# A graph network on one core: how edges are sorted by source, and where their records are scattered

## What was changed

- `setup` no longer waits for the 25.6 MB copy of the edge features; the stage that reads them does (`attr_copied`).
- The histogram becomes counts for blocks of 8 tiles: eight matmuls on a block give, by their overlapping output columns, the counts through each of its tiles, and one scan over all blocks gives each block's bases.
- The rank in the tile comes from a matmul of the tile's one-hot rows with themselves, a mask and a second matmul; the mask is multiplied on GpSimd. All places go to DRAM; nothing is scattered in the sort.
- The 784 scatters move: 48 into `units("d")`, 88, 72, 112 and 56 into the dense stages of the first layer (two), the second and the third, and 8 per turn (408) into the edge stage of the query-key layer, between its gathers.
- `units("s")` runs ahead of the last layer.

```diff
@@ setup
-                    eng.wait_ge(stored, 16 * (7 + n_more + 1))
+                    eng.wait_ge(stored, 16 * (7 + n_more))
...
-                                  attr_in.rearrange("(a b) d -> a (b d)", a=16)).then_inc(stored, 16)
+                                  attr_in.rearrange("(a b) d -> a (b d)", a=16)).then_inc(attr_copied, 16)
@@ sort_by_source, the counts (the one-hot tiles are made as before, and ohh is kept for all tiles)
+                            with eng.Fori(0, BLOCKS // 2) as i:
+                                for h in range(2):
+                                    eng.wait_ge(hot, i * 4 + 2 * h + 6)
+                                    eng.wait_ge(kept, i * 4 + 2 * h + 2)
+                                    for k in range(HALF):
+                                        mm = eng.matmul(
+                                            sums[:, h, k * NB:HALF * NB].rearrange("p (k n) -> p k n", n=NB), ohl[:, h, k, :],
+                                            ohh[:, bass.ds(i * STEP + h * HALF + k, 1), :].to_broadcast([P, HALF - k, NB]),
+                                            start=(k == 0), stop=(k == HALF - 1), skip_group_check=True)
+                                    mm.then_inc(summed, 1)
...
+                                    eng.activation(pre[:, bass.ds(i * STEP + h * HALF + 1, HALF - 1), :],
+                                                   sums[:, h, 0:(HALF - 1) * NB].rearrange("p (k n) -> p k n", n=NB), ACT.Copy)\
+                                        .then_inc(kept, 1)
+                                    eng.activation(totals[:, :, bass.ds(i * 2 + h, 1)].rearrange("p n o -> p (n o)"),
+                                                   sums[:, h, (HALF - 1) * NB:HALF * NB], ACT.Copy).then_inc(kept, 1)
@@ sort_by_source, the places: VectorE
+                            eng.tensor_scalar(both[:, h, :, 0:P], lrow[:, h, :].rearrange("p (t e) -> p t e", e=P), iota_col[:, :],
+                                              None, ALU.is_equal).then_inc(vec, 1)
+                            eng.tensor_tensor(base[:, h, :, :], pre[:, tiles(i, h), :],
+                                              bases[:, bass.ds(n, 1), :].to_broadcast([P, HALF, NB]), ALU.add).then_inc(vec, 1)
+                            eng.wait_ge(high, n + 1)
+                            eng.tensor_tensor(both[:, h, :, P + NB:WB], base[:, h, :, :], both[:, h, :, P:P + NB], ALU.subtract)\
+                                .then_inc(vec, by)
...
+                            eng.wait_ge(ranked, n_of(i, h) + 3)
+                            done("place", n - 1)
+                            eng.tensor_tensor(
+                                picked[:, :, :, :],
+                                got[:, h, :, P:WB].rearrange("p t (k n) -> p t k n", k=2),
+                                ohh[:, tiles(i, h), :].rearrange("p t (o n) -> p t o n", o=1).to_broadcast([P, HALF, 2, NB]),
+                                ALU.mult).then_inc(vec, 1)
+                            done("pick", n)
+                            eng.tensor_reduce(place[:, tiles(i, h)], picked[:, :, :, :].rearrange("p t k n -> p t (k n)"), AX.X,
+                                              ALU.add).then_inc(vec, 1)
...
+                        with eng.Fori(0, LAST) as i:
+                            begin(i + 1, 0, 1)
+                            end(i, 1, i * 2 + 2)
+                            begin(i + 1, 1, 1)
+                            end(i + 1, 0, i * 2 + 3)
@@ the places: TensorE (order: compare(n + 1), rank(n)), ScalarE, GpSimd
+                        def compare(i, h):
+                            n = n_of(i, h)
+                            eng.wait_ge(vec, at("rest", n))
+                            eng.wait_ge(vec, at("place", n - 1))
+                            for k in range(HALF):
+                                mm = eng.matmul(got[:, h, k, 0:WB], both[:, h, k, 0:P],
+                                                both[:, h, k, :], start=(k % 2 == 0), stop=False, skip_group_check=True)
+                            mm.then_inc(same, 1)
+                        def rank(i, h):
+                            n = n_of(i, h)
+                            eng.wait_ge(earlier_only, n + 3)
+                            for k in range(HALF):
+                                mm = eng.matmul(got[:, h, k, P + NB:WB], before[:, h, k, :],
+                                                ohh[:, bass.ds(i * STEP + h * HALF + k, 1), :].rearrange("p o n -> p (o n)"),
+                                                start=False, stop=(k % 2 == 1), skip_group_check=True)
+                            mm.then_inc(ranked, 1)
...
+                            eng.activation(both[:, h, :, P:P + NB], base[:, h, :, :], ACT.Copy).then_inc(high, 1)
...
+                            eng.activation(pairs[:, h, :, :],
+                                           got[:, h, :, 0:P], ACT.Copy)\
+                                .then_inc(kept, 1)
...
+                                eng.tensor_tensor(before[:, h, :, :], pairs[:, h, :, :],
+                                                  mask[:, :].rearrange("p (o e) -> p o e", o=1).to_broadcast([P, HALF, P]),
+                                                  ALU.mult).then_inc(earlier_only, 1)
@@ the scatters
+    class Scatter:
...
+        def feed(self, eng, n, slot):
+            at = self.first + n * self.count
+            eng.dma_start(self.recs[:, slot, :], edge_recs[:, bass.ds(at * 4, self.count * 4)]).then_inc(self.fed[slot], 16)
+            eng.dma_start(self.pos[:, slot, :], edge_pos[:, bass.ds(at, self.count)]).then_inc(self.fed[slot], 16)
+
+        def send(self, eng, lap, slot, which):
+            if which[0] == 0:
+                eng.wait_ge(self.fed[slot], lap * 32 + 32)
+                eng.sem_inc(self.told, 1)
+            for k in which:
+                eng.indirect_dma_start(
+                    out=order["s"]["recs"], out_offset=bass.IndirectOffsetOnAxis(ap=self.pos[:, slot, k:k + 1], axis=0),
+                    in_=self.recs[:, slot, 4 * k:4 * k + 4], in_offset=None).then_inc(self.landed[slot], 16)
+
+        def wait(self, eng, lap, slot):
+            eng.wait_ge(self.landed[slot], (lap + 1) * (16 * self.count))
@@ units, after its gathers on GpSimd; dense has the same ahead of everything on GpSimd
+                    if moving:
+                        moving.send(eng, 0, 0, range(scatter))
@@ attend_dot, on GpSimd after each four gathers of a turn
+                            moving.send(eng, t.lap, t.slot, range(2 * q, 2 * q + 2))
@@ the order of the stages
-    units("d")
-    units("s")
+    units("d", 48)
...
+    go(units, "s")
     go(dense, "3", x_sb, True, [node_a],
```

More of the change, by code:

```diff
@@ L136, in gnn_kernel @@
     table_d = dram("table_d", [2, UP], I32)
+    edge_recs = dram("edge_recs", [P, T * 4])
+    edge_pos = dram("edge_pos", [P, T], U32)
+    attr_copied = nc.alloc_semaphore("attr_copied")
     def setup():
@@ L230, in sort_by_source @@
     def sort_by_source():
+        BLOCKS = T // HALF
         with ExitStack() as c:
[L232 to L238, removed]
-            ph = Phase()
-            rows, made, turned, copied, saved = (ph.sem(n) for n in ("srt_rows", "srt_made", "srt_turned", "srt_copied", "srt_saved"))
@@ L243, in sort_by_source @@
-            with ExitStack() as c2:
[L244 to L251, removed]
+            ohh = sb("ohh", [P, T, NB], BF16, c)
@@ new lines, in sort_by_source, with at @@
+            ph = Phase()
+            V = ["lot", "base", "rest", "pick", "place"]
+            lrow_in = [ph.sem(f"rnk_rows{h}") for h in range(2)]
+            vec, high, same, ranked, earlier_only = (ph.sem(n) for n in ("rnk_vector", "rnk_high", "rnk_same", "rnk_ranked", "rnk_earlier"))
+            kept, saved = ph.sem("rnk_kept"), ph.sem("rnk_saved")
+            WB = P + 2 * NB
+            with ExitStack() as c2:
+                lrow = sb("rnk_lrow", [P, 2, HALF * P], BF16, c2)
+                both = sb("rnk_both", [P, 2, HALF, WB], BF16, c2)
+                base = sb("rnk_base", [P, 2, HALF, NB], F32, c2)
+                pairs = sb("rnk_pairs", [P, 2, HALF, P], BF16, c2)
+                before = sb("rnk_before", [P, 2, HALF, P], BF16, c2)
+                mask = sb("rnk_mask", [P, P], BF16, c2)
+                picked = sb("rnk_picked", [P, HALF, 2, NB], F32, c2)
+                place = sb("rnk_place", [P, T], F32, c2)
+                posu = sb("rnk_posu", [P, T], U32, c2)
+                got = ps("rnk_got", [P, 2, HALF, 2 * P], c2)
+                LAST = BLOCKS // 2 - 1
+                n_of = lambda i, h: i * 2 + h
+                tiles = lambda i, h: bass.ds(i * STEP + h * HALF, HALF)
+                def at(name, n):
+                    return (n + 3) * len(V) + V.index(name) + 1
@@ L254, in _ @@
                     def _(eng):
[L255 to L262, removed]
@@ L263, in _ @@
-                        eng.wait_ge(saved, 32)
```

(137 more changed lines are left out.)

205 lines of the change are left out of this document (120 added, 85 removed).

## What the kernel has to compute

```python
edge_index = jnp.stack([src, dst])
h = jnp.maximum(_layernorm(x), 0.0); x = x + _L0_gnn_ref(h, edge_index, ...)        # two GAT convolutions, softmax by dst
h = jnp.maximum(_layernorm(x), 0.0); x = x + _L1_gnn_ref(h, ..., src, dst)          # query-key attention, softmax by dst
h = jnp.maximum(_layernorm(x), 0.0); x = x + _L2_gnn_ref(h, edge_index, edge_attr)  # messages with edge features, sum by dst
h = jnp.maximum(_layernorm(x), 0.0); x = x + _L3_gnn_ref(h, ..., edge_weight, src, dst)  # attention, softmax by src
return x
```

## Baseline

| | before |
|---|---|
| time, median of 3 runs | 10815.13 us (10778.43 to 10817.95) |
| profiled execution, its own time | 10809.05 us |
| its span | 10807.1 us |
| TensorE busy, share | 5673.7 us, 52% |
| VectorE busy, share | 5991.2 us, 55% |
| GpSimd busy, share | 4735.5 us, 44% |
| ScalarE busy, share | 3424.8 us, 32% |
| mean granted TensorE clock | 0.673 of full |

### Profiler output for the unedited kernel

One profiled execution on the slowest core, in us unless ns is written; L12 is line 12 of the kernel. 1 busy time (PEld: TensorE's weight loads), 2 busy tenths in 40 slices (PEclk: granted clock), 3 DMA queues, 4 the chain that ended last, 5 costly groups with the idle time before them and its releaser, 6 DMA issues. The chain is left out here.

```text
span 10807.1 us, 130883 instructions
## 1 busy us (share of the span) xinstructions
PE 5673.7 (52%) x21517; PEld 4038.8 (37%) x21518; DVE 5991.2 (55%) x16005; ACT 3424.8 (32%) x7806; POOL 4735.5 (44%) x5092
## 2 busy tenths in 40 slices
PE   1333330455555535555546677675777763554544
PEld 1333330233333323333334444454555542333333
DVE  5555553455555645555557777784444454544545
ACT  0111110244444334444413333341222211444443
POOL 0555551344444145444404444443555542444442
PEclk7555555566666656666677787887787775666666
DMA  3222222233333133333315555552333332333332
GB/s 119 79 79 79 75 75 57 66 89 86 86 86 84 35 94 91 85 89 88 83 53 157 146 148 145 158 142 73 91 93 91 94 71 56 89 83 81 84 87 64
DMA packets 608540, 981.03 MB, mean 91 GB/s; under 512 B 315833, under 2 KB 370550, under 8 KB 608026
## 3 DMA queue, kind: packets, MB, share of 16 engines
q0 software_dynamic: 248160, 655.67, 23.1%
q1 hardware_dynamic: 359898, 299.06, 9.7%
q10 hardware_dynamic: 416, 25.60, 0.7%
HBM read 945.69 MB, written 60.94 MB: 93 GB/s over the span
## 5 line engine op out<-in xcount | busy, mean ns | idle before, releaser
L1488 POOL DMA_INDIRECT ad_ring<-tab_qv,ad_idx x816 | 775.8, 951 | 1100.2 <-PE ad_po L1690 282.4
L1028 POOL DMA_INDIRECT at_ring<-tab_s,at_idx x816 | 776.9, 952 | 1065.7 <-DVE at_rows L1068 541.5
L1028 POOL DMA_INDIRECT at_ring_0a<-tab_s,at_idx_0a x816 | 778.1, 954 | 1003.2 <-DVE at_rows_0a L1068 453.6
L1028 POOL DMA_INDIRECT at_ring_0b<-tab_s,at_idx_0b x816 | 777.5, 953 | 999.7 <-DVE at_rows_0b L1068 389.8
L458 POOL DMA_INDIRECT recs_s<-plc_recr,plc_posu x784 | 769.0, 981 | 871.7 <-DVE plc_ohl L405 288.9
L1836 POOL DMA_INDIRECT ae_ring<-tab_a,ae_idx x816 | 790.6, 969 | 353.7 <-issue 217.4
L438 PE MATMUL plc_got<-plc_base_sb,plc_lot 128*128 128x25 f32 x1568 | 487.9, 399 | 849.9 <-ACT plc_base_sb L448 367.8
L1188 PE MATMUL at_po_0b<-at_rows_0b,at_hot_0b 128*128 128x264 f32 x1632 | 628.7, 550 | 279.6 <-DVE at_begin_0b L101 226.9
L1188 PE MATMUL at_po_0a<-at_rows_0a,at_hot_0a 128*128 128x264 f32 x1632 | 647.4, 563 | 223.4 <-DVE at_begin_0a L101 82.8
L438 PEld LDWEIGHTS plc_got<-plc_base_sb,plc_lot 128*128 128x128 f32 x1568 | 393.1, 311 | 941.7 <-issue 540.1
L1188 PE MATMUL at_po<-at_rows,at_hot 128*128 128x260 f32 x1632 | 649.5, 566 | 175.1 <-DVE at_begin L101 50.2
(11 more groups left out here) (495 smaller groups left out, 13031.6 us busy)
## 6 DMA issues: line engine op xcount, KB each, us to landing
plc_krow<-keyrow_f SPq DMA_DIRECT2D x98, 512.0 KB
plc_lrow<-lorow_f SPq DMA_DIRECT2D x98, 512.0 KB
at_rr_0a<-relrow_d SPq DMA_DIRECT2D x102, 256.0 KB
at_rr_0b<-relrow_d SPq DMA_DIRECT2D x102, 256.0 KB
ad_rr<-relrow_d SPq DMA_DIRECT2D x102, 256.0 KB
ae_feat<-attr_pad SPq DMA_DIRECT2D x816, 32.0 KB
at_rr<-relrow_s SPq DMA_DIRECT2D x102, 256.0 KB
attr_pad<-in_edge_attr_dram ACTq DMA_DIRECT2D x1, 25000.0 KB
```

What stands on the lines that cost most here:

```text
L1028: eng.indirect_dma_start(out=ring[:, t.slot * STEP + u, :], out_offset=None, in_=table, in_offset=bass.IndirectOffsetOnAxis(ap=idx[:, t.sl ...
L1488: eng.indirect_dma_start(out=ring[:, t.slot * STEP + u, :], out_offset=None, in_=table, in_offset=bass.IndirectOffsetOnAxis(ap=idx[:, t.sl ...
```

## Measured

The kernel now needs 8.4% more time.

The changed kernel takes 11685.62 us (median of 10 runs, 11662.24 to 11729.43), the kernel before 10784.98 us (10 runs beside them, 10727.7 to 10817.95): ratio 1.0839, 95% interval 1.0817 to 1.0861. It is 901 us slower.

The account below looks back on a forecast made before the run. Barrier-separated stages were taken to pass on the sort's saving, less what moved scatters add: 10815 - 970 + 20 - 55 + 30 + 15 + 20 = 9875 us; predicted 9880 us, between 9750 and 10090 us.

Parts of the forecast that it names:

- disappear into idle time elsewhere for 65 us: Moved scatters: 30 us added in the query-key stage, 15 us in dense stages together, 20 us in units by destination.
- The forecast's strongest case against itself: Moved scatters hide nowhere: 784 x 1.28, about 1000 us, return in full; with 5 us a block, about 10,910 us.
- 408 scatters need 522 of the remaining 600. It nearly fits; I add 30 us: Query-key stage: of GpSimd's 1100 us idle, 262 lie ahead and some 235 are gaps; scatters nearly fit, 30 us added.
- Dense stages, forecast +15 us: First dense stage offers most of 193 us for 88 scatters of 113 us; dense stages together add 15 us.
- Place stage, forecast 4 us a block: Sort's place stage: 98 blocks fall from 13.9 to 4 us each, 390 us in all, saving 970 us.
- two buffers share it: Place stage: a block's chain from matmul to reduce is about 7 us long and shared by two buffers; 4 us taken.
- One reading of the stage before: Place stage before: GpSimd's scatters fill 769 us of 1362 us, gaps of 0.30 us most of the rest.
- the bounds of the forecast: GpSimd's mask in the place stage: at least VectorE's 1.23 us for 1024 elements, perhaps twice.
- Setup, forecast -55 us: VectorE's 88.81 us wait for first loads, mostly behind the edge-feature copy; unhooked gives back 55 us, small loads still queue.
- the units by destination (about 30 us for 20): Units by destination: the scatters moved there add 20 us.
- the counts (316 - 136 = 180 us where the histogram had 149, 31 us for 20): Counts in the sort: cost 20 us more for the scan and ScalarE's copies.

## Afterwards

### Why the prediction was wrong

It forecast 9880 us and a gain; the kernel lost 901 us. It took the sort's saving as net, because it let 784 scatters of about 1.27 us, some 1000 us of GpSimd's time, disappear into idle time elsewhere for 65 us. They cost about 1350 us there: 996 in the query-key edge stage, 322 in the four dense stages, about 30 in the units by destination. That is more than they cost alone, and more than the whole saving. The forecast's strongest case against itself, the scatters returning in full (10,910 us), was still too low.

- **The main cause: the scatters in the query-key edge stage, "408 scatters need 522 of the remaining 600. It nearly fits; I add 30 us".** That is the step that failed: GpSimd's idle time in the stage was taken as room for the scatters. The stage grew by 996 us. With these scatters taken into a stage of their own the edge stage was back at 1596 us (1613 before, 2610 changed) and the kernel at 11,216 us. Two things were wrong in it. The sum of idle time says nothing of the order in one queue: GpSimd stood before the first scatter of a turn, 1029 us over 49 turns, because its lists were loaded at the end of the turn before, with twelve gathers behind it. With the lists loaded early and nothing else changed, the stage took 2086 us, 523 less, and the kernel 11,189 us, 497 less.
- **The other half: idle time of GpSimd was taken as free for the others.** While GpSimd starts indirect transfers without a break, TensorE gets on slowly: 16.80 us for a block of the first dense stage that takes 3.1 to 3.6 us alone. In the edge stage, with the lists early, waits for landing after every six starts made the stage 113 us shorter and the kernel faster, 11,038 us, though they add waiting for GpSimd; if GpSimd had only lacked time, they would have made it slower. The other 360 us of the 473 that early lists left stay with the breaks in place, where GpSimd's starts and breaks fill some 37 of 39 us of a turn; how they divide wasn't tested.
- **Dense stages, forecast +15 us, measured +322 us.** The step that failed is the same: the idle time of GpSimd in the first of them, 193 us, was taken as room. The four loops grew by 80, 72, 120 and 51 us. With a break of 1.41 us after each fourth scatter the first loop went from 160 back to about 80 us; with a limit of four transfers under way and no break the blocks stayed at 16.8 us.
- **Place stage, forecast 4 us a block, measured 7.1 us**: from 316 to 1008 us for 98 blocks, a saving of 670 us instead of 970. The chain of one block was forecast at about 7 us and is; the step that failed is "two buffers share it", for the blocks don't overlap. The timeline of one block in the trace after, start us, us, engine, line:

```profile
609.10 0.57 DVE L448 TENSOR_REDUCE rnk_place<-rnk_picked 128x400 f32 x1
609.61 0.49 DVE L430 TENSOR_SCALAR rnk_both<-rnk_lrow,iota_col 128x1024 bf16<-128x1024 bf16 x1
610.01 0.36 DVE L432 TENSOR_TENSOR rnk_base<-pre,bases 128x200 f32 x1
610.41 0.38 ACT L503 ACTIVATE rnk_both<-rnk_base 128x200 bf16<-128x200 f32 x1 [5.90 <-DVE rnk_base L432]
610.69 1.00 ACT L508 ACTIVATE rnk_pairs<-rnk_got 128x1024 bf16<-128x1024 f32 x1
...
611.34 1.37 PE L476 MATMUL rnk_got<-rnk_both 128*128 128x178 bf16 x8 [3.18 <-DVE rnk_both L435]
611.77 2.12 POOL L529 TENSOR_TENSOR rnk_before<-rnk_pairs,rnk_mask 128x1024 bf16<-128x1024 bf16 x1 [5.07 <-ACT rnk_pairs L508]
...
614.03 1.16 PE L484 MATMUL rnk_got<-ohh,rnk_before 128*128 x8 [1.33 <-POOL rnk_before L529]
615.47 0.57 DVE L442 TENSOR_TENSOR rnk_picked<-rnk_got,ohh 128x400 f32<-128x400 f32 x1 [4.28 <-PE rnk_got L484]
616.18 0.57 DVE L448 TENSOR_REDUCE rnk_place<-rnk_picked 128x400 f32 x1
```

  The reduce of one block (609.10) is followed by the next one's compare and base (609.61, 610.01), then by ScalarE's copy of that base (610.41), and only behind it by its copy of the pairs of the block before (610.69), then GpSimd's mask (611.77), the second matmul (614.03), pick and reduce (616.18). ScalarE does the base of the next block ahead of the pairs of this one, and that ties the two buffers into one chain. This was read from the trace; no run changed the order. One reading of the stage before was wrong too, without weight in the sum: 784 gaps of 0.30 us are 235 of the 593 us that GpSimd's scatters left, not most of them. The mask is 2.12 us, within the bounds of the forecast (at least 1.23 us, perhaps twice that). The Trainium skill, page GPSIMD Engine Reference, section 3.1 on elementwise work, has 4497 ns for a `tensor_tensor` add of 2048 float32 elements; half of that, an estimate of 2.25 us, is near the 2.12 us that the trace has for this multiply of 1024 bf16 elements.
- **Setup, forecast -55 us, measured 0.** The step that failed is that without the wait for the copy the first loads come earlier. VectorE waited 88.81 us for them before and 88.80 us after, and SyncE waited ahead of issuing them:

```profile
92.86 0.96 DVE L226 CAST rec_rows<-raw_dst 112x896 f32<-112x896 int32 x1 [88.80 <-DMA raw_w<-pad_w]
```

```profile
SPq L151 <- DMA attr_pad<-set_zat: 80.1, 1, 80.1
```

  The barrier no longer counts the copy of the edge features, but SyncE still stands 80.1 us (80.6 before), for the small stores of setup; the copy itself lands after 84.8 us. That these stores queue behind it is an inference, since no run took the copy away.
- **Right**: the units by destination (about 30 us for 20), the counts (316 - 136 = 180 us where the histogram had 149, 31 us for 20).
- **Not seen at all**: the first two edge stages have no scatters and grew by 58 and 98 us, first to last gather. There the profile now has loads of instructions in steady state. The DMA queues in 500 us of the first edge stage, packets, MB and share, after and then before:

```profile
q0 software_dynamic: 11520, 31.96, 24.7%
...
q14 instruction: 25, 0.20, 0.1%
```

```profile
q0 software_dynamic: 12119, 33.65, 26.3%
q1 hardware_dynamic: 11170, 9.66, 6.9%
```

  25 packets of instructions in 500 us after and none before. That they cost these 156 us is not shown. In the changed kernel and all six variants both stages have these loads (61 or 62 packets in 1200 us) and take 1640 to 1667 us, against 1588 and 1558 us before, at much the same granted clock (0.65 to 0.69). But the last edge stage, whose function is the same, has hardly any (2 or 3 packets in 1200 us) in any of the eight traces, and still it ranges from 1590 to 1644 us. And the query-key stage took 2647 us with such loads (in the run with the dense scatters in stages of their own) and 2650 us without (in the run with breaks between the dense scatters), where the changed kernel has 2610. The cause of the 156 us stays open.

Together: 36 (the places begin 36 us later, 31 of them from the counts) - 670 (places) - 6 (from the last place or scatter to the units, 10 us before and 4 after) + 30 + 322 + 996 + 156 = 864 us, beside 861 us between the two spans.

### What to carry to other kernels

Before work is moved into another stage's idle time on a queue-driven engine, write down for one turn what stands behind each moved piece in that engine's order and when its operands are loaded; load them a turn ahead, at the head of the loading engine's turn. Don't let GpSimd start many indirect transfers in a row beside matmuls: here a short wait for landing after every few starts was faster both times it was tried. Splitting a stage whose transfers were already hidden behind its computing wins only if the transfers hide again; here 1362 us for both became 692 us and at least 784 x 1.27 = 996 us to be hidden.

### What the runs showed of the hardware

While GpSimd starts indirect transfers one after the other (1.27 us each), TensorE finishes about one instruction per 1.40 us, by the time of its blocks: 16.80 us for a block of 12, 39.20 us for a block of 28. The run begins at 1169.47 us and the loop reaches its second copy at 1189.75 us, 16 starts into the run and still in time; the next one, 24 starts into it, is already late. The slow pace ends about 11 us after the last start (1282 to 1293 us). It is not the clock, granted at 1.00 there, which is the 2.4 GHz level: with early lists the same loop had 0.50, the 1.2 GHz level, and took the same 160 us. Nor is it the DMA engines, 3% busy. The busy time of each engine in a stretch, with granted clock, DMA share and GB/s, after:

```profile
core 0: us, PE busy (x) PEld busy (x) DVE busy (x) ACT busy (x) POOL busy (x), PEclk, DMA share, GB/s
1190.00:1230.00 40.00, 7.75 (x18) 4.74 (x18) 8.47 (x22) 0.90 (x3) 30.55 (x32) 1.00 0.03 2
```

TensorE has 18 matmuls and 18 weight loads in 40 us, those of three blocks. A break of 1.41 us after every four starts ends it; a limit of four transfers under way, which never held a start back, doesn't. What lies between GpSimd and TensorE here stays open.

TensorE's own rows don't show it: its matmuls are recorded with 0.63 us as ever, and only the engines that wait for them are late. By the Trainium skill, page Perfetto Trace Analysis, section "Summary: the profiler window per engine type", the end of a TensorE instruction is an estimate; the trace agrees, since VectorE took up a product 8 us after its recorded end (1218.68 to 1226.71 us).

Loads of instructions can come into the steady state of a loop whose own code was not changed: 25 packets in 500 us where there were none, after code elsewhere in the program had changed. The two loops that have them ran 58 and 98 us longer; that the loads are the reason is not shown.
